# A graph attention and three graph convolutions on eight cores: doubled score matmuls, factors in another order, GpSimd's norm steps spread

## The chip, the cores and the metric

The kernel runs on the 8 cores of one Trainium2 chip. Each core computes one graph of the batch (3000 nodes, 64 features); nothing is exchanged between cores. The metric is the device time of the slowest core, in microseconds (us), as the median of several runs.

## The reference

Layer 0 is an attention over the graph, layer 1 three graph convolutions; each is followed by a residual and a layernorm. `adj` is 3000 x 3000 of zeros and ones.

```
feats   = einsum('bnf,hfo->bhno', x, kernel)                 # H = 4 heads of 16
f_self  = einsum('bnf,hfd->hbnd', x, attention_kernel)
f_other = einsum('bnf,hfd->hbdn', x, attention_kernel_2)
scores  = adj * (f_self @ f_other)
scores  = leaky_relu(scores, 0.2) / sqrt(16), and -1e9 where adj == 0
attn    = softmax(scores) * adj
x       = layernorm(x + relu(attn @ feats + bias))
y       = three times: A (H Wm) + H Ws + b, relu after the first two
out     = layernorm(x + y)
```

## The kernel before

A softmax needs the maximum of each row ahead of its exponentials. So the kernel works out the masked scores twice: once with nodes on the partitions, to take row maxima, and once turned, for the exponentials and the values. A **unit** of the maxima is one tile of 125 nodes, one head and one piece of 1000 columns, held in two PSUM banks: `scores_a` (L581) issues two matmuls of 500 columns, and VectorE adds the mask and takes the maximum over 125 x 1000 in one instruction, with a short one that reads the result (`maximum_a`, L930). There are 288 units. The first 60 (`AHEAD`) are the first stage, by themselves; the others are spread, as halves, over the loop of the attention.

**The start.** The factors `FS` and `FO` (self and other, each six chunks of 500 nodes) are computed from x: TensorE multiplies in f32 (L519), ScalarE takes the high part (L1245, f16), VectorE the split (L887). The table `FACTORS` gives their order. The first eight (`FACTORS_FIRST`) stand ahead of the first unit, in pairs whose two chunks sit in different halves of the partitions; they share three pairs of banks in turn, so a pair waits for the splits that free its banks. The last four are made inside the stage, one each behind units 18, 22, 26 and 30 (`LATE_AT`), and VectorE's split stands behind the maximum of that same unit. The node values (L554) are projected before units 0 and 3.

**The first stage.** Unit n uses bank pair n mod 3, so its matmuls wait for the maximum of unit n - 3 (`max_done`). Heads 0 and 2 lie in rows 0 to 48 of the factors, heads 1 and 3 in rows 64 to 112, so neighbouring units use different halves of the array's rows. GpSimd turns each piece of the adjacency (SyncE's loads, L436, four buffers) into a mask (L1436, three buffers), one piece per four units. Bounds for a scaling of layer 1 are worked out on the side: TensorE's `bound` behind units 6 and 14, VectorE's `absolute_weights`, `invert_bound` and `bound_of_next` behind units 1, 8 and 15.

**The loop.** 57 groups of eight items of exponentials and eight halves of maxima, then a tail of 120 items (456 to 575) without maxima: `relu_b` on VectorE (L978), scores, exponent and values on TensorE, exponentials on ScalarE. GpSimd makes the turned masks (L1446) three groups ahead, and once the values of a chunk (500 nodes) are done, its finish and layernorm. In the tail GpSimd's `center_nodes` (mean, subtract, squares) and `variance` go chunk by chunk at the steps `CENTERS_AT` and `VARIANCES_AT` (a step is two items), VectorE's sums at the items `SUMS_AT` and `SQUARE_SUMS_AT`. `center_nodes(c)` waits for the sum of squares of chunk c - 1, since all chunks share one buffer, `SQUARES`. Each engine runs its list in this written order. After the tail come the convolutions.

Of the kernel before, what the change touches and what calls it, by code (L numbers as in the profile page):

```python
# [151 lines left out]
def finish_in(g):  # L152
# [11 lines left out]
FULL_AT = tuple(2 * (e // 2 * 2) + 3 + e % 2 for e in range(FACTORS_FIRST)) + tuple(  # L164
    2 * e + 2 for e in range(FACTORS_FIRST, len(FACTORS)))
# [44 lines left out]
def build(nc, xt, x, adj, adjt, qk, kernel, bias, wt, bt, out):  # L210
    with ExitStack() as ctx:
# [175 lines left out]
        def factor_bank(e):  # L387

            if e < FACTORS_FIRST:
                return pW[:, 2 * (e % 3):2 * (e % 3) + 2, :]  # L390
            return pW[:, MISC:OUT + 1, :]
# [6 lines left out]
        def values_bank(v):  # L398
            return (pO, pO, misc, misc)[v]

        def values_count(v):

            return sorted(range(len(VALUES_AT)), key=lambda g: VALUES_AT[g]).index(v) + 1

# [14 lines left out]
        def _(sp):  # L419
# [61 lines left out]
            for p in range(2, 5):  # L481
                load_rows(p)
# [19 lines left out]
        def _(pe):  # L502
# [18 lines left out]

            def factors_first(i):

                pe.wait_ge(xv_in[FACTORS[2 * i][1] % NJ], 16)
                if i >= 1:
                    pe.wait_ge(split_done, max(2 * i - 2, 1))
                for p in range(PAIRS):
                    for e in (2 * i, 2 * i + 1):
                        if p == 0 and e % 2 == 1 and e >= 3:
                            pe.wait_ge(split_done, e - 2)  # L530
                        factor(e, p)
# [11 lines left out]
            def project_values(v):  # L543

                pe.wait_ge(v_in, 32)
                if VALUES_AT[v] == 0:

                    pe.wait_ge(consts, N_CONST)
                else:
                    pe.wait_ge(val_done, 2)  # L550
# [1029 lines left out]
```

## Time and profile before

| | us |
|---|---|
| Median of 3 runs | 759.2 |
| Lowest and highest run | 756.95 and 759.52 |
| Profiled execution, whole | 756.88 |
| Its span (slowest core, core 7) | 755.0 |
| Spans of the eight cores | 750.9 to 755.0 |
| TensorE busy | 692.6 |
| VectorE busy | 601.8 |
| ScalarE busy | 470.9 |
| GpSimd busy | 253.4 |

### The profile page before, as it was taken

To read this page: it belongs to the slowest core of one execution; us is meant where nothing else is said; L and a number is where in the kernel's file an instruction comes from. 1 tells how busy PE (TensorE), PEld (TensorE's weight loads), DVE (VectorE), ACT (ScalarE), POOL (GpSimd) and SP (SyncE) were. 2 spreads that over 40 slices of the span, in tenths; PEclk is the share of its full clock that TensorE was granted. 3 is DMA by queue.
4 is the path that set the end of the run, shared out by engine and by line. 5 is a ranking of instruction groups with operands and counts; after the bars stand their busy time and mean duration, and the time that the engine had idled before them with its cause. 6 is when DMAs were issued, how large, how long until landed. Compare 5 with 4: busy or idle time off the path is not lost.

```text
span 755.0 us, 13002 instructions; the slowest of 8 cores (750.9 to 755.0 us)
## 1 busy us (share of the span) xinstructions
PE 692.6 (92%) x4594; PEld 284.7 (38%) x4594; DVE 601.8 (80%) x1479; ACT 470.9 (62%) x923; POOL 253.4 (34%) x274
## 2 busy tenths in 40 slices
PE   4877799999999999999999999999888999999994
PEld 1532223434333333334333433334222335555542
DVE  3797998999999999999999999999978983120024
ACT  3301005999899999899898998899667871101100
POOL 1112233354343643464434734354246500000000
PEclk8655555999999999999999999999989999999997
DMA  8353354456465546455275555423115000000001
GB/s 176 100 148 91 105 135 134 132 135 178 122 167 135 146 122 160 131 138 159 83 187 136 138 155 133 134 58 84 48 27 161 27 0 2 1 1 1 2 14 27
DMA packets 32570, 76.08 MB, mean 101 GB/s; under 512 B 13994, under 2 KB 14378, under 8 KB 32506
## 3 DMA queue, kind: packets, MB, share of 16 engines
q1 hardware_dynamic: 32506, 75.27, 37.6%
q8 instruction: 36, 0.59, 0.3%
q14 instruction: 28, 0.23, 0.1%
HBM read 74.45 MB, written 0.77 MB: 100 GB/s over the span
## 4 chain that ended last, share of the span: by engine, by line
PE 79%; DVE 10%; ACT 5%; issue 3%; DMA 1%; POOL 0%; SPq 0%; DVEq 0%; POOLq 0%
PE pW L679 18%; PE pW L668 13%; PE pW L829 12%; PE pW L636 12%; PE pW L643 10%; DVE pW L930 5%; PE pW L590 4%; PE pW L519 3%; DVE pW L978 3%; ACT E L1283 2%; PE pW L760 1%; PE pW L581 1%; PE pW L833 1%; ACT pW L1275 1%; ACT FS L1245 1%
## 5 line engine op out<-in xcount | busy, mean ns | idle before, releaser
L1283 ACT ACTIVATE E<-pW 125x500 f32<-125x500 f32 x576 | 301.6, 594 | 31.4 <-PE pW L668 29.2
L941 DVE CUSTOM_DVE_ANT_0 pW<-pW,M 125x500 f32<-125x500 f32 x456 | 299.7, 698 | 12.4 <-PE pW L590 11.4
L636 PE MATMUL pW<-FS,FO 49*125 49x500 f16 x576 | 207.3, 415 | 4.0 <-DVE SH L968 2.2
L978 DVE SCALAR_TENSOR_TENSOR pW<-pW,MT 125x500 f32<-125x500 f32 x291 | 196.5, 702 | 10.3 <-PE pW L636 6.1
L668 PE MATMUL pW<-FQ,FO 49*125 49x500 f16 x576 | 186.6, 404 | 10.7 <-DVE pW L978 4.7
L1275 ACT ACTIVATE pW<-pW 125x500 f32<-125x500 f32 x285 | 161.5, 586 | 44.9 <-PE pW L636 42.4
L590 PE MATMUL pW<-FO,FS 49*125 49x500 f16 x456 | 173.8, 401 | 2.1 <-ACT ON L1268 2.0
L1436 POOL TENSOR_SCALAR M<-A 125x1000 bf16<-125x1000 f32 x72 | 73.7, 1024 | 289.2 <-PE pW L643 163.6
L643 PE MATMUL pW<-MT,ident 64*125 64x500 bf16 (+1 forms) x570 | 156.5, 380 | 0.0
L679 PE MATMUL pW<-E,VA 125*17 125x500 f32 x1152 | 151.5, 598 | 2.0 <-ACT OT L1322 1.8
L636 PEld LDWEIGHTS pW<-FS,FO 49*125 49x125 f16 x576 | 72.6, 133 | 142.3 <-issue 75.6
L668 PEld LDWEIGHTS pW<-FQ,FO 49*125 49x125 f16 x576 | 69.0, 133 | 80.9 <-PE pW L643 50.1
L829 PE MATMUL pW<-AT,M3S 125*64 125x500 fp8e4 x864 | 95.7, 376 | 1.5 <-DVE M3S L1153 1.5
L1446 POOL TENSOR_SCALAR MT<-AT 125x1000 bf16<-125x1000 f32 x72 | 73.7, 1024 | 24.0 <-issue 17.8
L1452 POOL TENSOR_SCALAR AT<-AT 125x1000 uint8<-125x1000 f32 x72 | 73.8, 1025 | 5.7
L581 PE MATMUL pW<-FO,FS 49*125 49x500 f16 x120 | 57.2, 630 | 17.5 <-DVE cm L930 14.5
L930 DVE CUSTOM_DVE_ANT_0 pW<-pW,M 125x1000 f32<-125x1000 f32 x60 | 70.2, 1230 | 2.1 <-PE pW L581 2.0
L643 PEld LDWEIGHTS pW<-MT,ident 61*125 61x125 f16 (+1 forms) x570 | 63.0, 133 | 17.4 <-issue 13.1
L590 PEld LDWEIGHTS pW<-FO,FS 49*125 49x125 f16 x456 | 56.0, 132 | 31.6 <-DVE cm L941 14.4
L829 PEld LDWEIGHTS pW<-AT,M3S 125*64 125x64 f16 x864 | 47.2, 110 | 48.2 <-issue 9.1
L941 DVE DVE_READ_ACCUMULATOR2_ANT cm<- 125x1 f32 x456 | 64.6, 142 | 0.0
L1153 DVE TENSOR_TENSOR M3S<-pW,M3S 125x512 f16<-125x512 f32 x9 | 6.2, 692 | 54.9 <-ACT M3S L1355 54.9
(112 smaller groups left out, 298.3 us busy)
## 6 DMA issues: line engine op xcount, KB each, us to landing
A<-in_adj SPq DMA_DIRECT2D x72, 437.5 KB
AT<-in_adj_turned SPq DMA_DIRECT2D x72, 437.5 KB
A<-in_adj SPq DMA_DIRECT2D x72, 50.8 KB
AT<-in_adj_turned SPq DMA_DIRECT2D x72, 50.8 KB
E<-in_x_turned SPq DMA_DIRECT2D x3, 250.0 KB, 5.1
X<-in_x SPq DMA_DIRECT2D x2, 375.0 KB
out<-H SPq DMA_DIRECT2D x6, 125.0 KB
WA<-in_layer_weights SPq DMA_DIRECT2D x4, 96.0 KB, 5.7
```

Source lines behind the costliest of these rows:

```text
L590: mm(half_bank(k)[0:P, 0:C], FS[rows_of(h), h // 2, P * t:P * t + P], FO[rows_of(h), h // 2, PIECE * j + C * a:PIECE * j + C * a + C], sta ...
L636: mm(bank_b(u)[0:P, 0:C], FO[rows_of(h), h // 2, P * i:P * i + P], FS[rows_of(h), h // 2, C * k:C * k + C], start=True, stop=True).then_in ...
L643: return mm(bank_b(u)[0:P, 0:C], ident16[rows, 0:P], MT[rows, e % RING, i % 2, :], start=False, stop=half == keys_of(u)[2] % 2, skip_group ...
L668: last = mm(bank_b(u)[0:P, 0:C], FO[rows_of(h), h // 2, P * i:P * i + P], FQ[rows_of(h), k % 2, h // 2, :], start=False, stop=not moved(u) ...
L679: last = mm(pO[32 * h:32 * h + V, 0:C], VA[:, i % T, h, :], place_e(TILE_ITEMS * i + h), start=(i % T == 0), stop=(i % T == T - 1))
L829: last = mm(bank[F * h:F * h + F, 0:C], M3[:, l % 2, t, a, :], AT[:, tile, N // 2 * h + C * j:N // 2 * h + C * j + C].bitcast(FP8), start= ...
L930: v.tensor_tensor_reduce(pu, pu, banks(M16[:, p % M_RING, :]), 1.0, NEG, ALU.add, ALU.max, cm[:, p // NJ % 2, h, 1 + p % NJ:2 + p % NJ]).t ...
L941: v.tensor_tensor_reduce(pu, pu, M16[:, p % M_RING, C * a:C * a + C], 1.0, NEG, ALU.add, ALU.max, cm[:, p // NJ % 2, h, 1 + at:2 + at]).th ...
L978: v.scalar_tensor_tensor(out=pu, in0=pu, scalar=0.0, op0=ALU.max, in1=MT[:, e % RING, i % 2, :], op1=ALU.add).then_inc(relu_done, 1)
L1275: nc.scalar.activation(pu, pu, ACT.Relu).then_inc(relu_act, 1)
L1283: nc.scalar.activation(place_e(u), bank_b(u)[0:P, 0:C], ACT.Exp, scale=0.2 / SCORE_SCALE ** 2).then_inc(exp_done, 1)
L1452: g.tensor_scalar(AT[:, 2 * q:2 * q + 2, C * k:C * k + C], AT32[:, e % AT_RING, :, :], ONE8, 0.0, ALU.mult, ALU.add).then_inc(at_done, 1)
```

## The change

All of it is in the order and number of instructions; what is computed stays the same.

- Ten matmuls of zeros (`warm`, 128 x 512) stand ahead of the first factor; they write a bank that is not in use yet. Their zeros are `OT`, which VectorE now sets first of all.
- Seven factors instead of eight stand ahead of the first unit, in another order, in four pairs of banks instead of three (`FACTOR_BANKS`). Unit 0 waits for five splits, unit 2 for six, unit 4 for seven. VectorE's seventh split stands behind the first maximum.
- ScalarE loads its table by a dummy activation on one element.
- Five factors are made inside the stage, behind units 25, 29, 33, 37 and 41; VectorE's split stands two units further back.
- `scores_a` issues each of its two matmuls twice, into the same bank, from scratch: four per unit.
- The node values are projected behind units 3, 9, 15 and 20, in one bank; the bounds behind units 6 and 12, VectorE's steps behind 4, 7 and 13.
- SyncE issues the loads of pieces 2 and 3 ahead of the weights of layer 1.
- In the tail, GpSimd's `center_nodes` of the first four chunks are four steps apart instead of two, VectorE's sums eight items apart instead of four.

```diff
-VALUES_AT = (0, 3, 0, 3)
+VALUES_AT = (3, 9, 15, 20)
-BOUNDS_AT = (6, 14)
-BOUND_STEPS_AT = (1, 8, 15)
+BOUNDS_AT = (6, 12)
+BOUND_STEPS_AT = (4, 7, 13)
-SUMS_AT = (462, 466, 470, 474, 540)
-SQUARE_SUMS_AT = (486, 490, 494, 498, 556)
-CENTERS_AT = (229, 231, 233, 235, 271)
-VARIANCES_AT = (245, 247, 249, 251, 283)
+SUMS_AT = (458, 466, 474, 482, 546)
+SQUARE_SUMS_AT = (470, 478, 486, 494, 558)
+CENTERS_AT = (229, 233, 237, 241, 273)
+VARIANCES_AT = (237, 241, 245, 249, 281)
...
-FACTORS = ((SELF, 0), (SELF, 3), (OTHER, 0), (OTHER, 3), (OTHER, 1), (OTHER, 4), (OTHER, 2), (OTHER, 5),
-           (SELF, 1), (SELF, 2), (SELF, 4), (SELF, 5))
-FACTORS_FIRST = 8
-LATE_AT = (18, 22, 26, 30)
+FACTORS = ((SELF, 0), (OTHER, 3), (OTHER, 0), (OTHER, 4), (OTHER, 1), (OTHER, 5), (OTHER, 2),
+           (SELF, 1), (SELF, 3), (SELF, 2), (SELF, 4), (SELF, 5))
+FACTORS_FIRST = 7
+FACTOR_BANKS = (1, 2, 0, 3, 1, 2, 3, 3, 3, 3, 3, 3)
+UNIT_NEEDS = {0: 5, 2: 6, 4: 7, UNITS: 12}
+LATE_AT = (25, 29, 33, 37, 41)
+WARM = 10
...
+            def warm():
+                pe.wait_ge(consts, 1)
+                zero = OT[:, :].bitcast(BF16)
+                for i in range(WARM):
+                    mm(misc[:, :], zero[:, 0:128], zero[:, 0:512], start=True, stop=True)
...
             def factors_first(i):
-                pe.wait_ge(xv_in[FACTORS[2 * i][1] % NJ], 16)
-                if i >= 1:
-                    pe.wait_ge(split_done, max(2 * i - 2, 1))
+                for e in (2 * i, 2 * i + 1):
+                    if e < FACTORS_FIRST:
+                        pe.wait_ge(xv_in[FACTORS[e][1] % NJ], 16)
+                        before = [b for b in range(e) if FACTOR_BANKS[b] == FACTOR_BANKS[e]]
+                        if before:
+                            pe.wait_ge(split_done, before[-1] + 1)
+                        elif FACTOR_BANKS[e] == 3:
+                            pe.wait_ge(consts, N_CONST)
...
             def scores_a(n):
-                if n == 0:
-                    pe.wait_ge(split_done, FACTORS_FIRST)
-                if n == UNITS:
-                    pe.wait_ge(split_done, len(FACTORS))
+                if n in UNIT_NEEDS:
+                    pe.wait_ge(split_done, UNIT_NEEDS[n])
                 if n >= 3:
                     pe.wait_ge(max_done, n - 2)
-                for a in range(2):
+                for a in (0, 0, 1, 1):
                     last = mm(bank_a(n)[0:P, a, 0:C], ...)
...
-            for e in range(FACTORS_FIRST):
+            for e in range(FACTORS_FIRST - 1):
                 split_factor(e)
             for at in range(AHEAD):
                 maximum_a(at)
+                if at == 0:
+                    split_factor(FACTORS_FIRST - 1)
...
-                if at in LATE_AT:
-                    split_factor(FACTORS_FIRST + LATE_AT.index(at))
+                if at - 2 in LATE_AT:
+                    split_factor(FACTORS_FIRST + LATE_AT.index(at - 2))
...
+            nc.scalar.activation(std[0:1, 0:1], part[0:1, 3:4], ACT.Identity)
             for e in range(FACTORS_FIRST):
                 take_high(e)
```

TensorE's list from the start, before: factors (L519), values (L554), the units' scores (L581), the first bound (L561 to L563).

```order
1 L519 MATMUL pW<-E,wqk 128x500 x16
2 L554 MATMUL pW<-wv,E 125x64 x12
3 L581 MATMUL pW<-FO,FS 125x500 x6
4 L554 MATMUL pW<-wv,E 125x64 x12
5 L581 MATMUL pW<-FO,FS 125x500 x8
6 L561 MATMUL pW<-bounded,WA 128x1
```

The same place after (the lines have moved: zeros L528, factors L519, scores L592, values L566, bound L573 to L575).

```order
1 L528 MATMUL pW<-OT 128x512 x10
2 L519 MATMUL pW<-E,wqk 128x500 x14
3 L592 MATMUL pW<-FO,FS 125x500 x16
4 L566 MATMUL pW<-wv,E 125x64 x6
5 L592 MATMUL pW<-FO,FS 125x500 x12
6 L573 MATMUL pW<-bounded,WA 128x1
```

The values now come in four parts of six matmuls between the units, and four units stand ahead of the first part with 16 matmuls, where three had six.

VectorE's list behind its first settings, before: splits (L887), the maximum and its read (both L930), the weights' absolute values (L893).

```order
16 L887 SCALAR_TENSOR_TENSOR FS<-pW,FS 128x2x500 x2
17 L887 SCALAR_TENSOR_TENSOR FO<-pW,FO 128x2x500 x6
18 L930 ISA pW,cm<-pW,M 125x2x500
19 L930 ISA cm 125x1
20 L930 ISA pW,cm<-pW,M 125x2x500
21 L930 ISA cm 125x1
22 L893 SCALAR_TENSOR_TENSOR WA<-WA 128x768
```

After (splits L898, maximum L941).

```order
16 L898 SCALAR_TENSOR_TENSOR FS<-pW,FS 128x2x500
17 L898 SCALAR_TENSOR_TENSOR FO<-pW,FO 128x2x500 x5
18 L941 ISA pW,cm<-pW,M 125x2x500
19 L941 ISA cm 125x1
20 L898 SCALAR_TENSOR_TENSOR FO<-pW,FO 128x2x500
21 L941 ISA pW,cm<-pW,M 125x2x500
22 L941 ISA cm 125x1
```

Two splits fewer stand ahead of the first maximum; one of them is now behind it.

GpSimd's list in the tail, before: turned masks (L1446), the 8-bit copy of the same piece (L1452), and `center_nodes` (L1494, L1496, L1501).

```order
217 L1494 TENSOR_SCALAR mean<-mean 125x4
218 L1496 TENSOR_TENSOR H0<-H0,mean 125x256
219 L1501 TENSOR_TENSOR SQUARES<-H0 125x256
220 L1494 TENSOR_SCALAR mean<-mean 125x4
221 L1496 TENSOR_TENSOR H0<-H0,mean 125x256
222 L1501 TENSOR_TENSOR SQUARES<-H0 125x256
223 L1446 TENSOR_SCALAR MT<-AT32 125x1000
```

After (mask L1461, copy L1467, `center_nodes` L1509 to L1516).

```order
217 L1509 TENSOR_SCALAR mean<-mean 125x4
218 L1511 TENSOR_TENSOR H0<-H0,mean 125x256
219 L1516 TENSOR_TENSOR SQUARES<-H0 125x256
220 L1461 TENSOR_SCALAR MT<-AT32 125x1000
221 L1467 TENSOR_SCALAR AT<-AT32 125x2x500
222 L1509 TENSOR_SCALAR mean<-mean 125x4
223 L1511 TENSOR_TENSOR H0<-H0,mean 125x256
```

A mask and its copy now stand between the first chunk's squares and the second chunk's steps.

## Rows read from the trace of the kernel before

**Rows 1.** The page: span, and TensorE's clock in 40 slices.
```profile
span 755.0 us, 13002 instructions; the slowest of 8 cores (750.9 to 755.0 us)
...
PEclk8655555999999999999999999999989999999997
```
**Rows 2.** Busy times by stretch; columns us, PE, PEld, DVE, ACT, POOL, PEclk, DMA, GB/s.
```profile
29.18:118.58 89.40, 72.58 (x177) 28.10 (x175) 81.04 (x146) 6.84 (x8) 21.50 (x21) 0.50 0.40 107
```
**Rows 3.** Timeline of the start, by engine; columns start, us, engine, line, operation, [idle before].
```profile
5.29 3.65 PE L519 MATMUL pW<-E,wqk 64*128 64x500 f32 x8 [5.29 <-DMA E<-in_x_turned]
12.87 5.34 PE L519 MATMUL pW<-E,wqk 64*128 64x500 f32 x10 [3.93 <-DVE FS L887]
19.05 3.60 PE L519 MATMUL pW<-E,wqk 64*128 64x500 f32 x8 [0.84 <-DVE FO L887]
...
9.01 1.28 ACT L1245 ACT_TABLE_LOAD   x1 [9.01 <-PE pW L519]
10.30 2.26 ACT L1245 ACTIVATE FS<-pW,part 128x1000 f16<-128x1000 f32 x2
...
11.52 2.31 DVE L887 SCALAR_TENSOR_TENSOR FS<-pW,FS 128x1000 f16<-128x1000 f32 x2 [5.96 <-ACT FS L1245]
29.18 1.21 DVE L930 CUSTOM_DVE_ANT_0 pW<-pW,M 125x1000 f32<-125x1000 f32 x1 [0.85 <-PE pW L581]
...
1.52 0.29 POOL L1417 CAST ident<-ident 128x128 f16<-128x128 f32 x1
20.63 1.02 POOL L1436 TENSOR_SCALAR M<-A 125x1000 bf16<-125x1000 f32 x1 [6.95 <-DMA A<-in_adj]
...
8.63 2.26 SPq L475 DMA_DIRECT2D WA<-in_layer_weights  x2
```
**Rows 4.** Busy times by stretch: the first three groups of the loop.
```profile
118.58:126.42 7.84, 7.02 (x28) 3.38 (x28) 6.64 (x20) 5.06 (x10) 3.07 (x3) 0.50 0.73 194
126.42:135.40 8.98, 8.92 (x52) 3.25 (x52) 7.02 (x20) 6.97 (x14) 3.07 (x3) 0.71 0.41 111
135.40:142.36 6.96, 6.87 (x52) 2.75 (x51) 6.95 (x20) 6.47 (x13) 3.07 (x3) 1.00 0.36 82
```
**Rows 5.** Timeline of TensorE: 38.4 to 38.6, 38.4 to 40.5, 63 to 67.
```profile
38.47 0.68 PE L581 MATMUL pW<-FO,FS 49*125 49x500 f16 x2
...
38.47 1.97 PE L581 MATMUL pW<-FO,FS 49*125 49x500 f16 x6
...
63.05 1.04 PE L519 MATMUL pW<-E,wqk 64*128 64x500 f32 x1
63.88 2.70 PE L519 MATMUL pW<-E,wqk 64*128 64x500 f32 x3
```
**Rows 6.** Busy times by stretch: the stage, and a pause in the tail.
```profile
30.00:40.00 10.00, 9.47 (x42) 6.37 (x41) 8.81 (x17) 0.96 (x2) 1.02 (x1) 0.50 0.18 50
63.40:66.80 3.40, 3.40 (x9) 1.47 (x8) 2.18 (x4) 0.17 (x1) 1.02 (x1) 0.50 0.51 140
541.60:543.80 2.20, 0.00 (x0) 0.00 (x0) 2.15 (x5) 0.73 (x2) 0.00 (x0) 1.00 0.01 4
544.60:554.80 10.20, 10.20 (x47) 2.88 (x39) 5.95 (x11) 5.23 (x11) 0.00 (x0) 0.50 0.00 0
```
**Rows 7.** VectorE in the stage: groups by line, then its timeline.
```profile
L930 DVE CUSTOM_DVE_ANT_0 pW<-pW,M 125x1000 f32<-125x1000 f32 x60 | 70.2, 1230 | 2.1 <-PE pW L581 2.0
L887 DVE SCALAR_TENSOR_TENSOR FS<-pW,FS 128x1000 f16<-128x1000 f32 x4 | 4.8, 1200 | 6.7 <-ACT FS L1245 6.7
...
41.88 0.28 DVE L912 TENSOR_SCALAR inverse<-pW 128x128 f32<-128x128 f32 x1
44.38 1.20 DVE L930 CUSTOM_DVE_ANT_0 pW<-pW,M 125x1000 f32<-125x1000 f32 x1
46.66 1.24 DVE L930 CUSTOM_DVE_ANT_0 pW<-pW,M 125x1000 f32<-125x1000 f32 x1
```
**Rows 8.** The tail, 531 to 573: VectorE's group of relus, GpSimd's and TensorE's timeline.
```profile
L978 DVE SCALAR_TENSOR_TENSOR pW<-pW,MT 125x500 f32<-125x500 f32 x50 | 31.0, 679 | 8.9 <-PE pW L636 6.1 <-POOL MT L1446 2.6
...
556.40 0.61 POOL L1501 TENSOR_TENSOR SQUARES<-H 125x256 f32<-125x256 f32 x1 [17.72 <-DVE var L1048]
...
543.80 0.42 PE L636 MATMUL pW<-FS,FO 49*125 49x500 f16 x1 [2.22 <-DVE SH L968]
```

More of the change, by code:

```diff
@@ L158 @@
 SELF, OTHER = 0, 1
-FACTORS = ((SELF, 0), (SELF, 3), (OTHER, 0), (OTHER, 3), (OTHER, 1), (OTHER, 4), (OTHER, 2), (OTHER, 5),
-           (SELF, 1), (SELF, 2), (SELF, 4), (SELF, 5))
-FACTORS_FIRST = 8
-LATE_AT = (18, 22, 26, 30)
-FULL_AT = tuple(2 * (e // 2 * 2) + 3 + e % 2 for e in range(FACTORS_FIRST)) + tuple(
-    2 * e + 2 for e in range(FACTORS_FIRST, len(FACTORS)))
+FACTORS = ((SELF, 0), (OTHER, 3), (OTHER, 0), (OTHER, 4), (OTHER, 1), (OTHER, 5), (OTHER, 2),
[4 more added lines that the diff above has]
+LATE_AT = (25, 29, 33, 37, 41)
+FULL_AT = tuple(4 * (e // 2) + 3 + e % 2 for e in range(FACTORS_FIRST // 2 * 2)) + tuple(
+    2 * e + 2 for e in range(FACTORS_FIRST // 2 * 2, len(FACTORS)))
+WARM = 10
 TURN_FIRST = UNITS + 2
@@ L387, in factor_bank @@
         def factor_bank(e):
-            if e < FACTORS_FIRST:
-                return pW[:, 2 * (e % 3):2 * (e % 3) + 2, :]
-            return pW[:, MISC:OUT + 1, :]
+            return pW[:, 2 * FACTOR_BANKS[e]:2 * FACTOR_BANKS[e] + 2, :]
         def factor_place(e):
@@ L398, in values_bank @@
         def values_bank(v):
-            return (pO, pO, misc, misc)[v]
-        def values_count(v):
-            return sorted(range(len(VALUES_AT)), key=lambda g: VALUES_AT[g]).index(v) + 1
+            return pO
         def rows_of(h):
@@ L472, in _ @@
                              kernel.rearrange("h f d -> f h d")).then_inc(v_in, 16)
+            for p in range(2, A_RING):
+                load_rows(p)
             for h in range(2):
@@ L480, in _ @@
                 sp.dma_start(WD[F * h:F * h + F, :, F * h:F * h + F], wt).then_inc(wd_in, 16)
-            for p in range(2, 5):
-                load_rows(p)
+            load_rows(A_RING)
             sp.dma_start(biasb[:, :], bias.rearrange("a b h d -> (a b h d)").partition_broadcast(P)
@@ L520, in factor @@
                    start=True, stop=True).then_inc(proj_full, 1)
-            def factors_first(i):
-                pe.wait_ge(xv_in[FACTORS[2 * i][1] % NJ], 16)
-                if i >= 1:
-                    pe.wait_ge(split_done, max(2 * i - 2, 1))
+            def warm():
[3 more added lines that the diff above has]
+                    mm(misc[:, :], zero[:, 0:128], zero[:, 0:512], start=True, stop=True)
+            def factors_first(i):
+                for e in (2 * i, 2 * i + 1):
[6 more added lines that the diff above has]
+                            pe.wait_ge(consts, N_CONST)
                 for p in range(PAIRS):
                     for e in (2 * i, 2 * i + 1):
-                        if p == 0 and e % 2 == 1 and e >= 3:
-                            pe.wait_ge(split_done, e - 2)
-                        factor(e, p)
+                        if e < FACTORS_FIRST:
+                            factor(e, p)
             def factor_late(e):
@@ L545, in project_values @@
                 pe.wait_ge(v_in, 32)
-                if VALUES_AT[v] == 0:
-                    pe.wait_ge(consts, N_CONST)
+                if v == 0:
+                    pe.wait_ge(split_done, FACTORS_FIRST)
                 else:
-                    pe.wait_ge(val_done, 2)
+                    pe.wait_ge(val_done, v)
                 for t in range(VALUE_TILES):
@@ L836, in convolutions @@
                 turn_back(GROUPS - 1)
+            warm()
             pe.wait_ge(w_in, 16)
-            for i in range(FACTORS_FIRST // 2):
+            for i in range(FACTORS_FIRST // 2 + 1):
                 factors_first(i)
             for n in range(AHEAD):
+                scores_a(n)
                 for g in range(len(VALUES_AT)):
@@ L844, in _ @@
                         project_values(g)
-                scores_a(n)
                 if n in LATE_AT:
@@ L865, in _ @@
             v = nc.vector
+            v.memset(OT[:, :], 0.0).then_inc(consts, 1)
             v.memset(part[:, :], 0.0).then_inc(part_set, 1)
@@ L1249, in place_values @@
             def place_values(v):
-                act.wait_ge(val_full, values_count(v))
+                act.wait_ge(val_full, v + 1)
                 cp(VA[:, VALUE_TILES * v:VALUE_TILES * v + VALUE_TILES, :, 0:D],
```

2 lines of the change are left out of this document (removed).

## The prediction

> **What bounds the kernel now.** I read the page first: a span of 755.0 us, whose line of slices shows a clock of 0.5 to 0.6 in the early slices and about 1.0 afterwards [rows 1]. So I left the averages and read the beginning by itself. Table by stretch: from the first maximum to the first item of the attention loop (29.18 to 118.58) DVE is busy 81.04 of 89.40 us and PE's granted clock is 0.50, that is 1.2 GHz, the lower of its two levels [rows 2]. VectorE bounds this stage: 60 maxima over 1000 columns that begin about 1.15 us apart (two from 44.38 to 46.66 [rows 7]), with GpSimd and PE waiting for them. Ahead of the stage stand 29.18 us of factors, a chain PE, ScalarE, VectorE and back to PE, in which DVE waits 5.96 us for the first factor and PE 3.93 us for its split, and so on in turn [rows 3]. Behind it the loop's first two groups take 7.84 and 8.98 us at clocks 0.50 and 0.71, where later ones take 6.96 [rows 4]. A last place is the tail of the attention, 531 to 573 us: DVE waits 6.1 us for PE and 2.6 us for GpSimd's masks there, after GpSimd sat 17.72 us on DVE's sum of squares [rows 8].
>
> **Part 1, the start.** Before, pair 2 of the factors (12.87) waits for the first split, because three banks are shared in turn, and ScalarE loads its table after PE is done (1.28 us at 9.01) [rows 3]. After, four factors go to four separate banks, the table is loaded earlier, and the ten zero matmuls come first. These start with the identity's last step (1.52 + 0.29, so 1.8 us) and take at most 10 x 0.43 = 4.3 us (512 columns; 0.42 us is the spacing of cold matmuls of 500, from 1.97 us for six in two rows of three [rows 5]), so the first pair starts at 6.1 instead of 5.29: +0.8. It takes 3.65 us at the low clock and about half at the high one. High: first factor ready at 7.9. Then ScalarE 1.18, 1.18 and the second split 1.20 free the banks of pair 3 at 11.5; pair 3 1.9, ScalarE 1.18, VectorE 1.20; PE waits for five splits only, at about 16, and a doubled unit lasts 4 x 0.21 + 0.2 = 1.0 us. The first maximum starts at 17. With everything at the low clock the same chain gives 21. PE works from 1.8 to some 10 us without a pause, and at the loop's start such work brought the clock from 0.50 to 1.00 [rows 4], so I take 17.5: 17.5 - 29.18 = **-11.7** (bounds -8 and -12.5). The masks are no obstacle: the third, used by the ninth maximum, was made by 21.65 before [rows 3], and its load now goes out ahead of the weights. Those weights (WA) are pushed back, and are first needed after the fifth maximum, at about 24; the last of them were issued from 8.63 on [rows 3], and two more pairs of loads are 2 us of issue. I cost that at nothing; if they are late, DVE waits with all maxima queued behind it.
>
> **Part 2, VectorE's own work in the stage.** The number of maxima stays. Seven factors instead of eight are ahead of it, and the seventh's split now comes after the first maximum: two more splits inside the stage, 2 x 1.20 = **+2.4** [rows 7]. The two bound detours (41.88 to 44.38, 2.5 us) stay [rows 7].
>
> **Part 3, VectorE's waits in the stage.** Now 6.7 us for four late factors and 2.0 us for scores [rows 7], together 89.40 - 81.04 = 8.4 us of idle. A late factor's split now stands two maxima further back, 2.3 us more cover, which is more than the longest wait of 2.3 us: **-8.4**.
>
> **Part 4, the doubled scores.** 120 matmuls of 500 columns more. Cost on PE: four matmuls are 4 x 0.42 = 1.67 us at the low clock and 0.83 at the high one, plus 0.2 until the result is there. A maximum takes 1.15. That would make PE the bound at 1.67, but units alternate between the two halves of the array's rows (49 rows at 0 or at 64), and two units run beside each other: in 0.2 us two matmuls start, and six take 1.97 us, not 2.7 [rows 5]. So PE needs 0.83 us a unit even at the low clock. Latency fits too: three banks give 2 x 1.15 = 2.3 us from a free bank to need, against 1.9. What doesn't fit at the low clock is a late factor: it holds its half for 3.5 us (63.05 to 66.58) [rows 5], a unit behind it is ready 3.5 + 1.9 = 5.4 us after issue where VectorE has 3 x 1.15 = 3.5: 1.9 us lost, five times, 9.7; the two bounds add about 1.5 each: 12.7. At the high clock 1.75 + 1.0 against 3.5: about nothing, I say 1 in all.
>
> What does the clock do? PE was busy 9.47 us of 10 from 30 to 40 and 3.40 of 3.40 from 63.4 to 66.8 and was granted 0.50 in both and behind both [rows 2, 6]. So a PE that is busy by the record is not yet one that gets 2.4 GHz. It rose in the loop's second group [rows 4]. It fell after a pause of 2.20 us in the tail [rows 6]. After the change the high clock is likely at the stage's start, but at the high clock the doubled unit occupies PE just as long as the single one did at the low (0.83 of 1.15 us), and VectorE's detours of 2.5 us still leave PE without a free bank for almost 2 us. So I expect the high clock to be lost at the first or second detour (bounds: never, and from the first unit on). I take the waits at **+8** (bounds 1 and 12.7) and leave the loop's cold start as it is (**0**, bound -2.9: 7.84 + 8.98 - 2 x 6.96 [rows 4]).
>
> The Trainium skill (TensorE: Matmul & The Clock Gate, Part 3: Packing small matmuls, The mechanism) says that matmuls start and end strictly in program order. By that a unit's second matmul, which has to wait 0.42 us for its half, would hold up the next unit's first, and two starts in 0.2 us could not be; the row speaks against it. By the rule a doubled unit would hold PE for three of its four slots, 1.25 us at the low clock, and the sum would be 60 x 0.1 = 6 us higher.
>
> **Part 5, GpSimd in the tail.** Before, the second chunk's squares wait for DVE's sum of squares at item 486 (17.72 us), with masks and four loads queued behind; DVE then waits 2.6 us for masks [rows 8]. After, each chunk's sum, square sum and variance are spread over groups; the longest wait is four items, 4 x 0.68 = 2.7 us [rows 8], and masks run three groups ahead. **-2.6** (bounds 0 and -6: part of the 6.1 us on PE belongs to the low clock that follows the 2.2 us pause). That pause, PE waiting for the bank of the turned shift (543.80 [rows 8]), stays: four sums stand ahead of the shift on DVE, as before. The work itself is the same.
>
> **Sum.** -11.7 + 2.4 - 8.4 + 8 + 0 - 2.6 = -12.3. The profiled execution took 756.9 us around its 755.0, close to the lowest run; the median is 2.3 higher. 756.9 - 12.3 = 744.6, so I say 745.
>
> **Rivals.** (a) The clock holds at 1.00 through the whole stage: start -12.2, waits 1, loop's start -2.9: 756.9 - 12.2 + 2.4 - 8.4 + 1 - 2.9 - 2.6 = 734. For it: PE has work in each unit; against it: the detours. The Trainium skill (same page, Part 1: The HAM clock gate) puts it that activity releases the throttle, which is the low state by default; by that alone this would be the likeliest, but 30 to 40 us was active and stayed at 0.50. Chance 0.27. (b) The clock is low throughout: start -9.2, waits 12.7: 752. Chance 0.13. (c) The start's gain is lost to late weights or masks that hold VectorE up by as much (12 us): 757, no change. Chance 0.08. (d) Slower: two doubled units do not share PE, each unit costs 1.67 us at the low clock, and PE takes DVE's place: 60 x (1.67 - 1.15) = +31, 775. It decides from 1.15 us a unit upward. Against it: the two starts in 0.2 us. Chance 0.04. My forecast has the remaining 0.48.
>
> **Range.** (a) to (c) with the tail's bounds: 732 to 757. A measurement of this kernel can tell about 0.5% (3.8 us) from no change, so 755.4 is the border: (a), (b) and the forecast lie below it, 0.27 + 0.13 + 0.48: faster 0.88; (c) is the same but for 0.01: same 0.07, slower 0.05.
>
> **What would show it.** The first maximum starts at 17 to 18 us; ScalarE's table load stands ahead of the first factor; the maxima are still 1.15 us apart where nothing else stands between (if 1.25 or 1.67, PE has become the bound); DVE's idle time in the stage is 1 (clock held) to 13 us (low); the first item of the loop comes at 100 to 113; GpSimd has no wait above 4 us in the tail and DVE none on masks. I'd be wrong if the granted clock stays at 1.00 past both detours, or if units don't overlap.

## The result, and the profile after

The changed kernel takes 755.8 us (median of 20 runs, 753.9 to 771.4) beside 758.5 us of the kernel before: a ratio of 0.9962, 95% interval 0.9951 to 0.9973. One of the 20, the one of 771.4 us, had a lower clock on the cores of one die and does not count in the ratio. The gain is 2.9 us, less than the 0.5% (3.8 us) that the prediction takes as the border of a change; the forecast was 14 us and a time of 745. The measured time lies inside the range of 732 to 757, at its slow end. The profiled execution has a span of 753.7 us beside 755.0 before [rows 1].

The page after, span and clock line (answers to [rows 1]):

```profile
span 753.7 us, 13265 instructions; the slowest of 8 cores (749.1 to 753.7 us)
...
PEclk8555555899999999999999999999999999999998
```

The low clock still fills the same slices. The beginning by stretch (as [rows 2]), then the timeline of the start by engine (as [rows 3]):

```profile
0.00:10.00 10.00, 7.99 (x26) 2.77 (x26) 4.25 (x17) 3.27 (x4) 0.97 (x7) 1.00 0.78 191
10.00:20.00 10.00, 8.12 (x22) 3.68 (x23) 6.63 (x7) 6.08 (x6) 3.07 (x3) 0.65 1.02 178
20.00:30.00 10.00, 9.31 (x36) 6.43 (x35) 8.78 (x16) 0.48 (x1) 1.02 (x1) 0.50 0.69 196
...
19.63:121.37 101.74, 97.23 (x321) 55.47 (x319) 83.54 (x146) 9.01 (x11) 21.51 (x21) 0.50 0.41 111
```
```profile
1.87 4.43 PE L528 MATMUL pW<-OT 128*128 128x512 bf16 x10 [1.87 <-POOL ident L1432]
6.23 3.62 PE L519 MATMUL pW<-E,wqk 64*128 64x500 f32 x16
11.88 5.92 PE L519 MATMUL pW<-E,wqk 64*128 64x500 f32 x12 [2.03 <-DVE FO L898]
...
0.72 1.28 ACT L1405 ACT_TABLE_LOAD   x1 [0.72 <-PEq L1565]
...
9.43 1.20 DVE L898 SCALAR_TENSOR_TENSOR FS<-pW,FS 128x1000 f16<-128x1000 f32 x1 [3.86 <-ACT FS L1258]
19.63 1.21 DVE L941 CUSTOM_DVE_ANT_0 pW<-pW,M 125x1000 f32<-125x1000 f32 x1 [1.59 <-PE pW L592]
```

The start did what it should: the sixteen records of the first four factors (eight matmuls in f32, two records each) take 3.62 us, where eight records took 3.65 before, and the table load stands ahead of them. The clock column says 1.00 for the first 10 us, but the ten zero matmuls of 512 columns take 4.43 us, 0.44 each, which is the pace of the low level: up to the first change the pace tells more than the column. The first maximum begins at 19.63 on this core and at 17.8 to 19.7 over the eight (median 18.2; before 27.7 to 29.2, median 28.9). But the stage behind it grew from 89.40 [rows 2] to 101.74 us, so the first loop item comes at 121.37, where it came at 118.58. VectorE's groups in the stage say why (as [rows 7]; busy, mean ns, idle before):

```profile
L941 DVE CUSTOM_DVE_ANT_0 pW<-pW,M 125x1000 f32<-125x1000 f32 x60 | 70.7, 1224 | 19.4 <-PE pW L592 13.4 <-remote 4.7 <-POOL M L1451 1.2
...
L898 DVE SCALAR_TENSOR_TENSOR FS<-pW,FS 128x1000 f16<-128x1000 f32 x5 | 6.0, 1194 | 0.0
L898 DVE SCALAR_TENSOR_TENSOR FO<-pW,FO 128x1000 f16<-128x1000 f32 x1 | 1.2, 1196 | 0.0
```

Before, it waited 6.7 us ahead of splits and 2.1 ahead of maxima [rows 7], of which 0.85 was ahead of the first one [rows 3]: 8.0 us inside the stage. Now nothing is ahead of splits and 19.4 ahead of maxima, 1.59 of it ahead of the first: 17.8 us. That and two more splits, 9.8 + 2.4, are 12.2 of the 12.3 us by which the stage grew. One late factor as TensorE and VectorE have it (timeline; in brackets the idle time before):

```profile
76.22 3.67 PE L519 MATMUL pW<-E,wqk 64*128 64x500 f32 x4 [0.83 <-DVE FS L898]
79.69 2.70 PE L592 MATMUL pW<-FO,FS 49*125 49x500 f16 x10
...
74.88 1.20 DVE L898 SCALAR_TENSOR_TENSOR FS<-pW,FS 128x1000 f16<-128x1000 f32 x1
...
77.11 1.24 DVE L941 CUSTOM_DVE_ANT_0 pW<-pW,M 125x1000 f32<-125x1000 f32 x1
81.59 1.21 DVE L941 CUSTOM_DVE_ANT_0 pW<-pW,M 125x1000 f32<-125x1000 f32 x1 [3.19 <-PE pW L592]
```

TensorE waits for VectorE's split of the last factor, whose bank the next factor takes, then spends 3.67 us on the factor's two matmuls (four records), and only then come the scores. The ten of them in 2.70 us, where one by one at 0.42 they would take 4.2, show that doubled units in different halves do share the array.

The tail (as [rows 8]):

```profile
L989 DVE SCALAR_TENSOR_TENSOR pW<-pW,MT 125x500 f32<-125x500 f32 x54 | 33.5, 679 | 5.8 <-PE pW L647 5.5
...
551.72 0.61 POOL L1516 TENSOR_TENSOR SQUARES<-H 125x256 f32<-125x256 f32 x1 [3.21 <-DVE var L1059]
```

GpSimd's wait of 17.72 us is 3.21, and VectorE waits for no mask. From the first loop item to the start of the last relu it takes 495.8 us, 498.5 before (medians of the eight cores: 494.7 and 498.3). On the profiled cores, then, the attention as a whole got no shorter: its last relu ends at 617.6 us before and at 617.9 after. What the span gained lies behind it, in the convolutions, which take 137.4 us on two of the eight cores before and 135.8 on the other six and on all eight after; no part of the change is in the convolutions.

### The profile page after: what moved, and what is told of

The parts are those of the page before. It is cut to its first block, busy times and chain, and to the rows that moved or that the text cites. A ratio compares the mean times of both kernels' runs of the same rounds, so it can differ in the third digit from the quotient of the medians.

```text
span 753.7 us, 13265 instructions; the slowest of 8 cores (749.1 to 753.7 us)
## 1 busy us (share of the span) xinstructions
PE 714.0 (95%) x4724; PEld 309.6 (41%) x4724; DVE 601.9 (80%) x1479; ACT 471.7 (63%) x924; POOL 253.4 (34%) x274
## 4 chain that ended last, share of the span: by engine, by line
PE 76%; DVE 13%; ACT 4%; issue 3%; DVEq 0%
PE pW L690 16%; PE pW L840 12%; PE pW L679 12%; PE pW L647 11%; PE pW L654 9%; PE pW L592 5%; DVE pW L952 4%; DVE pW L989 4%; PE pW L601 3%; ACT E L1296 2%; DVE pW L941 2%; PE pW L519 2%; PE pW L771 1%; PE pW L844 1%; ACT pW L1288 1%
## 5 line engine op out<-in xcount | busy, mean ns | idle before, releaser
L601 PE MATMUL pW<-FO,FS 49*125 49x500 f16 x456 | 174.2, 402 | 2.1 <-ACT ON L1281 2.0
L941 DVE CUSTOM_DVE_ANT_0 pW<-pW,M 125x1000 f32<-125x1000 f32 x60 | 70.7, 1224 | 19.4 <-PE pW L592 13.4
L1461 POOL TENSOR_SCALAR MT<-AT 125x1000 bf16<-125x1000 f32 x72 | 73.7, 1024 | 37.1 <-issue 32.5
L592 PE MATMUL pW<-FO,FS 49*125 49x500 f16 x240 | 79.1, 629 | 1.0 <-DVE cm L941 1.0
L1467 POOL TENSOR_SCALAR AT<-AT 125x1000 uint8<-125x1000 f32 x72 | 73.8, 1025 | 5.7
L654 PEld LDWEIGHTS pW<-MT,ident 61*125 61x125 f16 (+1 forms) x570 | 63.1, 134 | 17.8 <-issue 13.7
L601 PEld LDWEIGHTS pW<-FO,FS 49*125 49x125 f16 x456 | 56.1, 132 | 31.7 <-DVE cm L952 14.4
L592 PEld LDWEIGHTS pW<-FO,FS 49*125 49x125 f16 x240 | 40.0, 217 | 34.3 <-issue 19.3
```

Source lines behind the costliest of these rows:

```text
L592: last = mm(bank_a(n)[0:P, a, 0:C], FS[rows_of(h), h // 2, P * t:P * t + P], FO[rows_of(h), h // 2, PIECE * j + C * a:PIECE * j + C * a + ...
L601: mm(half_bank(k)[0:P, 0:C], FS[rows_of(h), h // 2, P * t:P * t + P], FO[rows_of(h), h // 2, PIECE * j + C * a:PIECE * j + C * a + C], sta ...
L654: return mm(bank_b(u)[0:P, 0:C], ident16[rows, 0:P], MT[rows, e % RING, i % 2, :], start=False, stop=half == keys_of(u)[2] % 2, skip_group ...
L941: v.tensor_tensor_reduce(pu, pu, banks(M16[:, p % M_RING, :]), 1.0, NEG, ALU.add, ALU.max, cm[:, p // NJ % 2, h, 1 + p % NJ:2 + p % NJ]).t ...
```

## The experiments

**First four: the doubling, the norm's order, the zero matmuls.** Times are medians of all executions, ratios are to the kernel before, measured beside it.

```diff
-                for a in (0, 0, 1, 1):
+                for a in range(2):
```

> The changed kernel with each score matmul of the maxima done once (240 matmuls of 500 columns become 120). Theory A, the doubling ate the start's gain, since the clock stayed at 0.50: VectorE's idle time between the first maximum and the first loop item falls from 19.4 us to under 8 us, the first loop item comes at 107 to 111 instead of 121.4, and the kernel takes 742 to 746 us. Theory B, the new order (late factors, values and bounds at other places) is what costs: idle time stays above 14 us, the first loop item stays at 117 to 121 and the kernel takes 752 to 756 us. Theory C, the doubled matmuls keep part of the stage's early clock up: the first maximum or the first six units come more than 2 us later than in the changed kernel, and only half of the 12 us appears (748 to 751).

Measured: 747.5 us, ratio 0.9854 (0.983 to 0.9878), 8.3 us less than the changed kernel. First maximum at 17.95, first loop item at 110.6. VectorE's group of maxima in that stretch:

```profile
L941 DVE CUSTOM_DVE_ANT_0 pW<-pW,M 125x1000 f32<-125x1000 f32 x60 | 70.5, 1224 | 9.2 <-PE pW L592 9.2
```

The doubling cost 8.6 us of idle time (17.8 less 9.2, which has no wait ahead of the first maximum in it), and the clock gave nothing back for it: theory A. But I had expected less than 8 us to be left and a time of at most 746; what keeps 9.2 us there is a second question. The stage takes 92.7 us (seven of eight cores; 92.3 on the eighth), where the changed kernel takes 100.4 to 101.7.

```diff
 (the kernel before)
-                for a in range(2):
+                for a in (0, 0, 1, 1):
```

> The kernel before with each score matmul of the maxima done twice and nothing else. Theory A: VectorE's idle time in the stage grows from 8.4 us to 18 to 22 us, most of it behind the four late factors and the two bounds, and the kernel is 8 to 14 us slower than before (1.011 to 1.018). Theory B (the order is what costs): less than 3 us slower. If units did not share the array, maxima would lie 1.67 us apart and it would be 30 us slower.

Measured: 764.9 us, ratio 1.0074 (1.0052 to 1.0095), 6.3 us more. Idle time 17.4 us (9.8 ahead of maxima, 7.6 ahead of splits) where it was 8.8. The stage takes 95.4 to 96.6 us, median 96.6, where it took 89.2 to 89.6. So the doubling alone is a loss, smaller than I said; maxima did not lie 1.67 us apart. And most of it is not behind the late factors, as I had expected: the waits ahead of their splits grew by 0.9 us only.

```diff
-SUMS_AT = (458, 466, 474, 482, 546)
-SQUARE_SUMS_AT = (470, 478, 486, 494, 558)
-CENTERS_AT = (229, 233, 237, 241, 273)
-VARIANCES_AT = (237, 241, 245, 249, 281)
+SUMS_AT = (462, 466, 470, 474, 540)
+SQUARE_SUMS_AT = (486, 490, 494, 498, 556)
+CENTERS_AT = (229, 231, 233, 235, 271)
+VARIANCES_AT = (245, 247, 249, 251, 283)
```

> The changed kernel with the four lists of GpSimd's norm steps of the kernel before. My prediction gave the new lists -2.6 us (bounds 0 and -6), so this kernel should be 2.6 us slower than the changed one (758.4), with a wait of GpSimd of about 17 us on VectorE's sum of squares at items 480 to 500, and VectorE waiting for GpSimd's masks again for 2 to 3 us. Rival: the gain between first loop item and last relu (2.4 to 4.6 us shorter after the change) comes from elsewhere, then it is within 0.8 us of the changed kernel (755 to 756.6).

Measured: 758.95 us, 3.1 more than the changed kernel. VectorE's relus and GpSimd's squares in the tail of this kernel:

```profile
L989 DVE SCALAR_TENSOR_TENSOR pW<-pW,MT 125x500 f32<-125x500 f32 x50 | 31.1, 677 | 7.9 <-PE pW L647 5.0 <-POOL MT L1461 2.6
...
556.48 0.61 POOL L1516 TENSOR_TENSOR SQUARES<-H 125x256 f32<-125x256 f32 x1 [16.63 <-DVE var L1059]
```

The old wait and the old 2.6 us on masks are back. The tail's term is shown.

```diff
 (scores once)
-            warm()
```

> The changed kernel with each score matmul once and without the ten zero matmuls at its start. If the high clock of the start is what they bring: pair 1 of the factors (16 matmuls of 400 columns by two and two) takes 3.6 to 5 us more in all at the low clock, the first maximum comes 2 to 4 us later than in the kernel with single scores, and the kernel takes 2 to 4 us more than that. Rival: the clock's fall at 12 to 21 us leaves the zero matmuls worth nothing; then the 4.4 us they take come back and the first maximum is at most 1 us later or even earlier, and the time is within 1 us of that kernel.

Measured: 747.6 us, 0.05 from the kernel with them; first maximum at 17.2 to 18.2. TensorE's timeline of core 3 has the reason:

```profile
4.55 5.65 PE L519 MATMUL pW<-E,wqk 64*128 64x500 f32 x16 [4.55 <-DMA E<-in_x_turned]
11.93 1.95 PE L519 MATMUL pW<-E,wqk 64*128 64x500 f32 x8 [1.72 <-DVE FO L897]
```

The first sixteen records, at 6.23 to 9.85 in the changed kernel, start 1.7 us earlier and end 0.35 us later, and the next eight already come at the high pace (0.24 us each). The zero matmuls are worth nothing. (The columns are 500, not 400 as I had written.)

**Next four: what keeps the 9.2 us, and can the clock be held?**

```diff
 (scores once)
-                if at - 2 in LATE_AT:
-                    split_factor(FACTORS_FIRST + LATE_AT.index(at - 2))
+                if at in LATE_AT:
+                    split_factor(FACTORS_FIRST + LATE_AT.index(at))
```

> The kernel with single scores, in which the splits of the five late factors stand again right behind the maximum that stood ahead of them before the change (two maxima earlier than in the changed kernel). My prediction said that two more maxima of cover are worth 8.4 us. Theory (the cover only moved the wait: TensorE now waits for the split until it may write the next late factor into the same bank, and its scores come late by as much): VectorE's idle time stays at 8 to 10 us, now ahead of the splits (about 1.4 us each) and no longer ahead of the maxima, and the time is within 1.5 us of the kernel with single scores (746 to 749). Rival (the cover is worth something beside another loss): it is 4 to 8 us slower (751.5 to 755.5).

Measured: 746.3 us, ratio 0.9839 (0.9812 to 0.9866). VectorE's groups in the stage:

```profile
L941 DVE CUSTOM_DVE_ANT_0 pW<-pW,M 125x1000 f32<-125x1000 f32 x60 | 70.2, 1225 | 1.2 <-PE pW L592 1.1
...
L898 DVE SCALAR_TENSOR_TENSOR FS<-pW,FS 128x1000 f16<-128x1000 f32 x5 | 6.0, 1199 | 9.5 <-ACT FS L1258 9.5
```

Most of the wait is in the other place: 9.5 us ahead of splits, 1.2 ahead of maxima. That is 10.7 us where the kernel with single scores has 9.2, and the stage takes 94.3 us on all eight cores where that one takes 92.7. So the cover of two maxima, to which the prediction gave 8.4 us, is worth 1.5 to 1.6 us. The time is 1.2 us shorter all the same, and this says nothing of the cover: from the first loop item to the last relu the slowest core needed 498.6 us there, and no core more than 495.7 here. TensorE never waits for a split ahead of a late factor here; with the cover it does, four times (see the last section).

```diff
 (scores once; factor_late waits only where p is 0)
-LATE_AT = (25, 29, 33, 37, 41)
+LATE_AT = (23, 28, 33, 38, 43)
-                if n in LATE_AT:
-                    factor_late(FACTORS_FIRST + LATE_AT.index(n))
+                for p in range(PAIRS):
+                    if n - p in LATE_AT:
+                        factor_late(FACTORS_FIRST + LATE_AT.index(n - p), p)
-                if at - 2 in LATE_AT:
+                if at - 3 in LATE_AT:
```

> The kernel with single scores, in which a late factor's four matmuls stand one behind each of four units instead of together, late factors begin five units apart (23, 28, 33, 38, 43), and a split stands three maxima behind its factor's first matmul. Theory: what is late is TensorE, which serves its queue in order with 3.3 us of factor ahead of a unit that VectorE needs within 3.5 us. One matmul of 0.83 us fits into each unit's slack: the 8.0 us of waits around late factors fall below 1.5, the first loop item comes at 102 to 105, and the kernel takes 739.5 to 742.5 us. Rival, the waits follow from ScalarE's and VectorE's own chain (split 1.2 us, high half 1.2 us) and only change place: 746 to 749 us.

Measured: 744.8 us, ratio 0.982 (0.9791 to 0.9849), first loop item at 106.0 to 108.4, stage 89.6 us instead of 92.7: about half of what I expected. One reason may lie in the edit (no run tests it): a factor is two matmuls, not four (an f32 matmul leaves two records), so they stand behind two units, 1.67 us ahead of each, and not 0.83 us ahead of each of four. TensorE and VectorE at one late factor:

```profile
75.46 2.00 PE L519 MATMUL pW<-E,wqk 64*128 64x500 f32 x2 [1.48 <-DVE FS L899]
...
78.34 1.21 DVE L942 CUSTOM_DVE_ANT_0 pW<-pW,M 125x1000 f32<-125x1000 f32 x1 [0.69 <-PE pW L592]
```

The first of the two matmuls (two records) still waits 1.48 us for the split, and VectorE then 0.69 and 0.44 to 0.55 us for the scores behind: 1.1 to 1.2 us each time, where it was 1.56 to 2.36.

```diff
 (late factors spread, five apart)
-                for a in range(2):
+                for a in (0, 0, 1, 1):
```

> The same as the kernel with spread late factors, with each score matmul done twice. If the doubling costs 8 us because one half of the array is oversubscribed near a late factor (at the low clock in five units, 5 x 1.16 = 5.8 us, the half that has the factor gets 2.5 x 1.67 + 3.33 = 7.5 us of matmuls, 1.7 us too much, five times), then it costs as much here: 7 to 11 us more than with single scores (748 to 752). If it costs so only where a factor's four matmuls stand together, it costs under 4 us (742 to 745).

Measured: 754.3 us, 9.5 more than with single scores: the price stays where the factors are spread. The number fell in the range that I took from the count of one half's matmuls, but that count puts all of it at the late factors, and the waits there grew by 4.8 us only (4.6 to 9.4); the rest came at other units. The count is not shown by this run.

```diff
 (scores once, in scores_a)
+                zero = OT[:, :].bitcast(BF16)
+                for a in range(2):
+                    mm(bank_a(n)[0:P, a, 0:C], zero[:, 0:P], zero[:, 0:C], start=True, stop=True)
```

> The kernel with single scores, with two zero matmuls of 128 rows and 500 columns ahead of each unit's two scores, into the same bank (written over by the scores). They take both halves of the array. Does the kind of work decide the clock? If the granted clock stays at 0.50 in the stage as with doubled scores, a unit costs TensorE 1.25 to 1.67 us, maxima lie so far apart and the kernel takes 753 to 778 us. If it holds at 1.00 (rival a of the prediction), a unit costs 0.63 to 0.83 us, maxima stay 1.16 us apart, the waits at late factors fall under 3 us, and the kernel takes 736 to 742 us.

Measured: 800.5 us, ratio 1.0552, outside both ranges, and the cores part. Spans and mean clocks:

```profile
core 4: 792.0 us, clock 0.895
core 5: 736.5 us, clock 0.982
core 6: 785.6 us, clock 0.908
```

Core 5, from its first maximum to its first loop item, and core 6; then a unit on each, core 6 first (TensorE's timeline):

```profile
18.25:105.66 87.41, 83.03 (x325) 32.49 (x323) 82.69 (x148) 8.99 (x11) 21.51 (x21) 1.00 0.48 128
...
17.95:154.99 137.04, 135.38 (x324) 47.80 (x323) 86.43 (x146) 8.99 (x11) 21.57 (x21) 0.56 0.32 86
```
```profile
62.15 1.09 PE L593 MATMUL pW<-OT 128*125 128x500 bf16 x2
63.17 1.09 PE L595 MATMUL pW<-FO,FS 49*125 49x500 f16 x2
64.20 1.09 PE L593 MATMUL pW<-OT 128*125 128x500 bf16 x2
...
44.55 0.64 PE L593 MATMUL pW<-OT 128*125 128x500 bf16 x2
45.11 0.63 PE L595 MATMUL pW<-FO,FS 49*125 49x500 f16 x2
45.70 0.64 PE L593 MATMUL pW<-OT 128*125 128x500 bf16 x2
```

With this work core 5 held 1.00 through the whole stage; in the five other executions one to four of the eight cores did as well, by their spans of 737 to 739 us and mean clocks of 0.98. On core 6 and four others the clock fell at 33 to 36 us, around the bounds; on cores 4 and 7 it was 0.50 already at 28; none of the seven got it back before 145 us. At 0.50 a unit costs 2.05 us (two steps of 1.02), at 1.00 it costs 1.15. The one core that held it shows what the clock of rival (a) is worth here: a stage of 87.4 us instead of 92.7 with single scores. Even there VectorE waited 4.4 us ahead of maxima, 0.76 to 0.90 at each late factor, so the high clock halves these waits and does not remove them.

**Last four: the two parts of the wait, and the best kernel.**

```diff
 (late factors spread, now six apart)
-VALUES_AT = (3, 9, 15, 20)
+VALUES_AT = (3, 8, 12, 15)
-LATE_AT = (23, 28, 33, 38, 43)
+LATE_AT = (18, 24, 30, 36, 42)
```

> The kernel with spread late factors, which now begin six units apart (18, 24, 30, 36, 42), with the four groups of values at 3, 8, 12, 15 to make room. At five apart TensorE still waited 1.2 to 1.5 us for VectorE's split before a factor's first matmul (the bank is the same one), and VectorE then waited 1.13 us for scores behind each of four factors, and 1.08 us at the end. Theory (what is left is that wait for the bank): with one more unit between them it is gone, VectorE's idle time in the stage falls from 5.8 to under 1.8 us, the first loop item comes at 102.5 to 104.5 and the kernel takes 739.5 to 742 us. Rival: another link (ScalarE's high half, or the values now closer to the bounds) takes its place, then 743.5 to 747 us.

Measured: 741.0 us, ratio 0.9775 (0.9747 to 0.9804), the fastest kernel of the study beside the same without zero matmuls below. VectorE's maxima up to 110 us:

```profile
L942 DVE CUSTOM_DVE_ANT_0 pW<-pW,M 125x1000 f32<-125x1000 f32 x60 | 70.3, 1225 | 3.8 <-PE pW L592 3.8
```

The time is as expected; the idle time is not (3.8 instead of under 1.8). The waits at late factors are down to 0.83, 0.15 and 0.19 us, the longest at unit 20, behind the first one; TensorE no longer waits for a split. New is one of 1.81 us at unit 13: the third group of values and the second bound now both stand behind unit 12.

```diff
 (scores once, late factors whole, split two maxima later)
-VALUES_AT = (3, 9, 15, 20)
+VALUES_AT = (3, 8, 12, 15)
-LATE_AT = (25, 29, 33, 37, 41)
+LATE_AT = (18, 24, 30, 36, 42)
```

> The kernel with single scores and whole late factors (four matmuls together, split two maxima later, as in the changed kernel) which begin six units apart instead of four. This parts the two causes. By the wait for the bank alone, all 8.0 us at late factors would go (740 to 742). By the 3.3 us of factor ahead of the next unit alone nothing would go (747 to 748). Theory, both: the first late factor, which had no split ahead of it, made VectorE wait 0.96 us and the others 1.56 to 2.36, so all five should now cost 0.96: 8.0 becomes 4.8, and the kernel takes 743.5 to 745 us.

Measured: 743.65 us, ratio 0.9814 (0.9786 to 0.9842). VectorE's maxima:

```profile
L941 DVE CUSTOM_DVE_ANT_0 pW<-pW,M 125x1000 f32<-125x1000 f32 x60 | 70.4, 1223 | 8.0 <-PE pW L592 5.8 <-remote 2.2
```

The five waits at late factors are 1.09, 0.96, 1.09, 0.97 and 1.23 us, 5.3 in all instead of 8.0, and TensorE has no wait for a split any more. So both parts are shown: the wait for the bank, with the close spacing that brings it, was 2.7 us of the idle time, the whole factor ahead of a unit 5.3, which spreading cut to 1.2 (e9). The stage as a whole is 1.4 us shorter, since the 1.81 us at unit 13 are here too; the other 2.5 us of the 3.9 lie in the loop, where the slowest core took 498.6 us in e1 and 495.8 here, and are no merit of the edit.

```diff
 (e9 without the ten zero matmuls)
-            warm()
```

> The kernel with late factors spread and six apart, without the ten zero matmuls at the start. With whole late factors and single scores these made no difference (747.53 with them, 747.58 without). If that holds here too, this is within 1 us of the one with them; if the clock of the first units matters now that the waits are gone, it is 1 to 3 us slower.

Measured: 741.2 us, ratio 0.9777 (0.9744 to 0.981): no difference again.

```diff
 (scores once)
-                for a in range(2):
+                for a in ((0, 0, 1, 1) if 22 <= n < 48 else (0, 1)):
```

> The kernel with single scores, in which only the 26 units 22 to 47, the stretch of the late factors, have their scores done twice. From the waits listed in the traces, doubling all 60 adds 4.6 us at the late factors and 5.6 at the first units, the bounds, the values and unit 51. So this one should be 3.5 to 5.5 us slower than with single scores (751 to 753). If the doubling's whole price of 8.3 us lies at the late factors, as my prediction put it (9.7 of 12.7), it takes 755 to 756; if it lies elsewhere, 747.5 to 749.

Measured: 751.5 us, 4.0 more than with single scores, idle time 12.3 instead of 9.2, stage 96.1 instead of 92.7. At most half of the doubling's price lies at the late factors.

## Why the prediction was wrong

| term | predicted, us | measured, us | from |
|---|---|---|---|
| start | -11.7 | -10.7 | first maxima, median of eight cores, 28.9 to 18.2 |
| two more splits in the stage | +2.4 | +2.4 | six of 1.20 instead of four |
| waits removed by the cover | -8.4 | +1.2 | idle 8.0 before, 9.2 with single scores |
| waits from doubled scores | +8 | +8.3 | changed kernel less e1 |
| loop's cold start | 0 | 0 | clock 0.50, then 0.71, as before |
| tail | -2.6 | -3.1 | e3 less changed kernel |
| sum | -12.3 | -1.9 | the whole: -2.9 by the ratio; on the 1.0 between them see the last section |

- **The step that failed** is Part 3: "A late factor's split now stands two maxima further back, 2.3 us more cover, which is more than the longest wait of 2.3 us: -8.4". The waits ahead of the splits did go to 0.0, but 9.2 us stood ahead of the maxima in their place. What the cover is worth is e5 less e1, 1.5 us of idle time. The step left out three things.
  - Who waits for the split. All late factors share one bank and begin four units apart; with the later split TensorE waits 1.21 to 1.47 us for it ahead of four of the five factors, with the scores behind. Six units apart (e10) that is gone, and 2.7 us of idle time with it.
  - The factor itself. Its two matmuls, 3.3 us, stand in TensorE's list ahead of the next unit, and no place of the split changes that: 5.3 us in e10, 1.2 once they are spread (e9). Part 4 has this sum for doubled scores; for single ones it gives 3.5 + 0.83 + 0.2 = 4.5 us against 3.5, about 1 us a factor, and Part 3 put it at nothing.
  - The fifth late factor. Its split is in the sum (half of the +2.4), its wait is not. Without the cover (e5) five factors bring the idle time to 10.7 us, where four had 8.0.

  From e1 to e10 and e9 the stage went from 92.7 to 91.3 and 86.9 us. Besides, the step took away all of the 8.4 us of idle time, though only the 6.7 ahead of splits are what a later split can cover.
- **The start** was right in its links (four banks, the table, the seventh factor behind the first maximum). It was 1 us short, and 2.1 on the profiled core, where the twelve records of the last pairs took 5.92 us because the clock fell at 13.0; on three cores that kept 1.00 to 20 us they took 4.1. My statement that the zero matmuls bring the clock was not needed: the factors bring it themselves (e4).
- **The doubled scores** cost what I took, 8.3 us for 8, but that was luck: 8 stood between 1 and 12.7 for a clock that is high at first, and with the clock low from 22 us on at the latest the prediction's own figure is the 12.7. Units of the two halves do overlap, so TensorE did not become the bound (rival d). The Trainium skill's rule (TensorE: Matmul & The Clock Gate, Part 3: Packing small matmuls, The mechanism) that matmuls start in program order would have given 1.25 us a unit; the ten in 2.70 us, 1.08 a unit of four, speak against it here too. The same rule says that matmuls end in program order, and with that the trace agrees in the signals (80.48 and 80.56 us in the last section). The split between places was off: I put 9.7 of 12.7 at the late factors. By the trace the waits there grew from 8.0 to 11.1 us, 3.1 of the 8.6, and by e12 it is 4.0 of 8.3 us of time. The rest is at the first units, the two bounds, the values and unit 51, where single scores waited 1.1 us in all and doubled ones 6.7.
- **The clock** fell sooner than at the first detour, for good between 13 and 22 us, and then stayed at 0.50 to the loop with TensorE busy 97.23 of 101.74 us. My reason for leaving the loop's start alone held.
- **The tail** was right in mechanism and near in size.
- **The rivals.** (b), low clock throughout, 752, was nearest in its premise; it kept the -8.4 and so missed by the same step (and took -9.2 for a start to which Part 1 gives 21 - 29.18 = -8.2). (c) has the right time for a wrong reason: late weights cost nothing, and a mask 1.2 us once. The bounds of the range do not follow from the sums either: (a) and (c) with the tail's bounds give about 731 to 759. The marker that shows the miss is VectorE's idle time, forecast at 13 us at most and measured at 17.8, and the first loop item with it, at 121.4 instead of 113 at most. The two conditions under which I said I would be wrong, a clock of 1.00 past both detours and units that do not overlap, both failed to come: I had bounded the doubling, and not asked where a removed wait goes.

## What to carry to other kernels

When a wait is covered by moving the waiting step back, look for whoever waits for that step in turn: with one buffer and a fixed spacing of its users, most of the wait only changes its engine (10.7 us against 9.2 here). Long work on an engine that serves others in order is better spread in pieces that fit each one's slack than hidden behind a later consumer; here spacing and spreading together took 5.8 us off the stage without less work, and 6.5 off the kernel's time. Where cores differ by some us in another stage, judge such an edit by its own stage, core by core: by the kernel's time e5 looked faster. Work done only to hold a clock is a bet that every core must win: one to four of eight did, and the slowest sets the time.

## What was unexpected

- TensorE's record was busy 97.23 of 101.74 us with 49-row matmuls at 0.50, and with 128-row zero matmuls between them core 5 was busy 83.03 of 87.41 us at 1.00. Yet core 6, busy 135.38 of 137.04 with the same work, was mostly at 0.50: the same instructions ran at either level for 100 us, by whether the clock had been lost by 36 us.
- A unit's scores can be done and yet not reach VectorE. In the kernel with single scores (TensorE and VectorE, core 3) a late factor stands behind unit 37 in the program, in rows 64 to 127, and the next unit, 38, uses rows 0 to 48:

```profile
76.81 1.17 PE L519 MATMUL pW<-E,wqk 64*128 64x500 f32 x1 [1.47 <-DVE FS L898]
76.83 1.09 PE L592 MATMUL pW<-FO,FS 49*125 49x500 f16 x2
77.78 1.87 PE L519 MATMUL pW<-E,wqk 64*128 64x500 f32 x2
79.05 0.67 PE L592 MATMUL pW<-FO,FS 49*125 49x500 f16 x1
79.44 1.04 PE L519 MATMUL pW<-E,wqk 64*128 64x500 f32 x1
...
80.56 1.21 DVE L941 CUSTOM_DVE_ANT_0 pW<-pW,M 125x1000 f32<-125x1000 f32 x1 [1.57 <-PE pW L592]
```

  Counted through the stage, the two scores at 76.83 are those of unit 38. They start ahead of the factor's second matmul (78.61), which stands before them in the program, and their records end at 77.92. But VectorE takes unit 38 only at 80.56, 0.08 us behind the end of the factor's last record (80.48): the signal came in program order, the start did not. This is the wait of 1.57 us at three of the five late factors. The wait of 2.36 is at the one of four with a bank wait whose next unit shares its rows, so that its scores had to be computed behind it.
- Beside the experiments stand 44 executions of the kernel before that count. In 15 of these, one to three cores have a mean clock of 0.98 to 0.99, where all others have 0.90 to 0.92, and each time such a core is the slowest: median 760.8 us against 757.5 in the other 29. None of the 19 executions of the changed kernel that count has such a core. The median of all 44 is 758.3 us, so 0.8 us of the gain of 2.9 may come from such executions (an estimate, since the clocks of the 20 runs of the result are not on record core by core); the sum of -1.9 in the table fits the rest. A core that had the high clock nearly throughout took 758.2 us in the median, where the others took 752.5, the opposite of what rival (a) assumes. No trace of one was kept, and the cause stays open.
- From the first loop item to the last relu the cores of one execution need 492.3 to 498.6 us (e1). The longest, core 5, had a clock of 0.78 from 120 to 130 us and 0.50 from 540 to 550, the shortest, core 7, 1.00 in both. That is up to 6 us on the slowest core, and no run here settles what decides it.
